# One block for recurrence, heads and first attention, with outer products on VectorE and the output product moved

**Profiler page.** The page is one execution under the profiler, slowest core; times in us unless marked ns, Lnnn a source line. Parts: engine busy times, 40 slices in busy tenths (PEclk is TensorE's granted clock), DMA queues, the critical chain, the costliest instruction groups (busy, mean ns, idle before and its releaser), DMA issues. The chain is left out here.

```text
span 1421.1 us, 22832 instructions; the slowest of 8 cores (1403.3 to 1421.1 us)
## 1 busy us (share of the span) xinstructions
PE 1249.7 (88%) x7758; PEld 749.1 (53%) x7758; DVE 943.8 (66%) x2033; ACT 641.7 (45%) x903; POOL 728.5 (51%) x748
## 2 busy tenths in 40 slices
PE   7778789999899898899989899888999998977886
PEld 3334345544457764445444687544544456864446
DVE  5866566689834576676996374857589844546764
ACT  5567455445434425454544344354455444223342
POOL 2614275576563255745767434367556654314551
PEclk8989899999999999899999998999999999986799
DMA  4001210000001223000000023210000001213001
GB/s 127 1 23 48 79 29 17 8 24 15 3 23 50 68 61 91 24 9 24 9 16 24 12 79 89 72 35 9 16 16 16 9 23 45 79 41 105 9 1 49
DMA packets 56946, 52.37 MB, mean 37 GB/s; under 512 B 10976, under 2 KB 45952, under 8 KB 56832
## 3 DMA queue, kind: packets, MB, share of 16 engines
q1 hardware_dynamic: 56832, 50.91, 13.0%
HBM read 32.58 MB, written 0.13 MB: 23 GB/s over the span
## 5 line engine op out<-in xcount | busy, mean ns | idle before, releaser
L1008 ACT ACTIVATE probs<-banks 128x768 f32<-128x768 f32 (+1 forms) x192 | 186.3, 970 | 213.1 <-PE banks L1080 197.6
L811 DVE TENSOR_TENSOR prob_sum<-prob_sum,probs 128x384 f32<-128x384 f32 (+1 forms) x192 | 191.8, 999 | 62.7 <-POOL probs L925 42.1
L937 POOL TENSOR_TENSOR prob_sum<-prob_sum,probs 128x384 f32<-128x384 f32 (+1 forms) x192 | 223.9, 1166 | 5.1 <-POOL prob_sum L937 4.9
L1100 PE MATMUL banks<-probs,values 128*64 128x512 f32 (+3 forms) x960 | 190.3, 494 | 0.0
L508 DVE TENSOR_REDUCE earlier<-banks 128x1 f32<-128x512 f32 x192 | 123.3, 683 | 65.7 <-PE banks L716 65.6
L944 POOL TENSOR_TENSOR mixed<-mixed,recip 128x512 f32<-128x512 f32 x48 | 62.7, 1306 | 175.1 <-ACT recip L613 175.1
L716 PE MATMUL banks<-kh,qh 64*128 64x512 f32 (+3 forms) x576 | 124.7, 397 | 28.3 <-DVE maxima L510 18.5
L1080 PE MATMUL banks<-qh,kh 64*128 64x512 f32 (+2 forms) x576 | 115.5, 414 | 33.6 <-ACT probs L1008 23.1
L925 POOL TENSOR_SCALAR_AFFINE_SELECT probs<-probs 128x256 f32<-128x256 f32 x168 | 89.5, 546 | 85.8 <-ACT probs L1008 85.5
L510 DVE CUSTOM_DVE_ANT_0 unused<-banks,causal 128x128 bf16<-128x128 f32 (+1 forms) x192 | 86.2, 486 | 66.9 <-PE banks L716 64.2
L459 POOL TENSOR_TENSOR swapped<-swapped,sin 128x512 f32<-128x512 f32 x64 | 86.9, 1358 | 76.1 <-DMA swapped<-raw 76.1
(11 more groups left out here) (269 smaller groups left out, 2484.7 us busy)
## 6 DMA issues: line engine op xcount, KB each, us to landing
swapped<-raw SPq DMA_DIRECT2D x272, 64.0 KB, 2.0
wgu<-in_wg_dram SPq DMA_DIRECT2D x56, 128.0 KB, 2.1
wgu<-in_wu_dram SPq DMA_DIRECT2D x56, 128.0 KB, 2.3
wd<-in_wd_dram SPq DMA_DIRECT2D x56, 128.0 KB, 2.4
wq<-in_wq_pairs_dram SPq DMA_DIRECT2D x4, 512.0 KB, 3.5
wo<-in_wo_pairs_dram SPq DMA_DIRECT2D x4, 512.0 KB, 3.9
shift_row<-maxrow SPq DMA_DIRECT2D x104, 2.0 KB
mixed<-in_x_dram SPq DMA_DIRECT2D x2, 256.0 KB, 3.8
```

Of the source, the lines that this page charges most:

```text
L811: dve.tensor_tensor(to, to, m.probs[s % PROBS][:, 0, column:column + HALF - q0], ALU.add).then_inc(m.s_add_v, 1)
L937: pool.tensor_tensor(to, to, m.probs[s % PROBS][:, 1, column:column + HALF - q0], ALU.add).then_inc(m.s_add_p, 1)
L1008: act.activation(to[:, :, q0:HALF], scores.rearrange("p (i q) -> p i q", i=2)[:, :, q0:HALF], ACT.Exp, scale=1.0 / math.sqrt(HD)).then_inc ...
L1100: mm = pe.matmul(heads[i * HD:(i + 1) * HD, q0:HALF], m.values[k_slot(kh)][:, (kt + x) % 4, g * HD:(g + 1) * HD], probs[:, i, column:colum ...
```

**Old kernel.**

- time, median of 3 (lowest, highest): 1414.13 us (1411.21 to 1416.42)
- profiled execution, its time / its span: 1423.04 us / 1421.1 us
- TensorE busy: 1249.7 us, 88%
- VectorE busy: 943.8 us, 66%
- ScalarE busy: 641.7 us, 45%
- GpSimd busy: 728.5 us, 51%

**Reference program.**

```python
xn = _layernorm(x)
x = x + branch(xn) + decoder(xn)

# branch: linear recurrence over 1024 tokens, 16 heads of 8x8 state, then full attention
def step(M, inp):
    g_t, k_t, v_t, q_t = inp
    M = g_t[..., None, None] * M + k_t[..., None] * v_t[..., None, :]
    return M, jnp.einsum('bhd,bhde->bhe', q_t, M)
Q = _l2norm(_lin(Hseq, Wq, bq)); K = _l2norm(_lin(Hseq, Wk, bk)); V = _lin(x, Wv, bv)
attn = softmax(einsum('bhqd,bhkd->bhqk', Q, K) * softplus(temp))
out = _lin(einsum('bhqk,bhkd->bhqd', attn, V), Wo, bo)

# decoder: 4 layers, T=1024, C=128, 16 query heads and 4 key heads of 64, 8 experts of 256
x = clip(res + attention(rms(x) * ln1), -100, 100)
x = clip(res + moe(rms(x) * ln2, top2), -100, 100)
```

**Modification.** The three blocks become one (`branch_block`), with semaphores of its own for each part. VectorE makes the outer product, reading the value rows from PSUM; ScalarE's copy of them is gone. The first key half of the heads is worked on during the last two pieces, ScalarE squares in place of VectorE, and key splits come before the rest. The last group's heads are copied to lasting tensors; their reciprocal and product are done in layer 0 (`branch_shares`), their rows are stored there (`branch_rows`), and the output product and the add to `own_sum` are done at the start of the last block. The projections of layer 0 are loaded once `seqT` is complete. Tensors are laid out anew so that the branch's and the decoder's can live in one block.

```diff
+def branch_shares(dve, m, part):
+    if part == 1:
+        dve.reciprocal(m.last_den[:, :], m.last_den[:, :]).then_inc(m.s_last_den, 1)
+    else:
+        dve.wait_ge(m.s_last_den, 1)
+        dve.tensor_tensor(m.last_heads[:, :], m.last_heads[:, :], m.last_den[:, :], ALU.mult).then_inc(m.s_last_den, 1)
+
+def branch_rows(sp, m):
+    sp.wait_ge(m.s_last_den, 2)
+    for j in range(4):
+        sp.dma_start(m.mixedT[P - 32 + AD * j:P - 32 + AD * (j + 1), :], m.last_heads[32 * j:32 * j + AD, :]).then_inc(m.s_mixedT, 16)
...
 # layer_block, SyncE and VectorE
+                if layer == 0 and v == WRING + 2:
+                    branch_rows(sp, m)
...
+                if layer == 0 and i in (1, 2):
+                    branch_shares(dve, m, i)
...
 # last_block, VectorE and TensorE
+            dve.wait_ge(m.s_wo, 1)
+            dve.tensor_tensor(m.own_sum[:, :, :], m.bank[0][:, 0:OWN].rearrange("p (t c) -> p t c", c=C), m.own_sum[:, :, :],
+                              ALU.add).then_inc(m.s_joined, 1)
...
+                else:
+                    pe.wait_ge(m.s_joined, 1)
...
+            pe.wait_ge(m.s_mixedT, 4 * 16)
+            for t in range(OWN_TILES):
+                mm = pe.matmul(m.bank[0][:, t * C:(t + 1) * C], m.mixedT[:, t * P:(t + 1) * P], m.w_branch_out[:, :], start=True, stop=True)
+            mm.then_inc(m.s_wo, 1)
...
 # recurrence: GpSimd and ScalarE before, VectorE after
-                pool.tensor_tensor(m.outer[i % 2][:, :], m.value_wide[i % 2][:, :], m.key_wide[i % 2][:, :],
-                                   ALU.mult).then_inc(m.s_outer, 1)
...
-                act.copy(m.value_wide[i % 2][:, :], m.bank[2][:, :]).then_inc(m.s_value_wide, 1)
...
+            def outer(i):
+                dve.wait_ge(m.s_value_ready, i + 1)
+                dve.wait_ge(m.s_key_wide, i + 1)
+                if i >= 2:
+                    dve.wait_ge(m.s_state, i - 1)
+                dve.tensor_tensor(m.outer[i % 2][:, :], m.bank[2][:, :], m.key_wide[i % 2][:, :], ALU.mult).then_inc(m.s_outer, 1)
...
+                dve.tensor_tensor_scan(m.state[:, j, half, :], m.decay[i % 3][:, :], m.outer[i % 2][:, :],
+                                       m.state[:, j, 0, HALF - 1:HALF] if half else 0.0,
+                                       ALU.mult, ALU.add).then_inc(m.s_state, 1)
+                if i + 1 < pieces:
+                    outer(i + 1)
...
 # TensorE, around the end of the recurrence
+                if i == pieces - 2:
+                    head(0)
+                if i == pieces - 1:
+                    head_sum(0)
+            gather(pieces - 1)
...
+            head(1)
+            split(0)
+            split(1)
+            head(2)
+            head_sum(1)
+            head_sum(2)
+            for n in range(2, len(JOBS)):
+                split(n)
...
 # end of the full attention
-            for i in range(2):
-                pe.wait_ge(m.s_scratch[i], 16 * 4 * groups // 2)
-            pe.wait_ge(m.s_probs, len(steps))
-            for t in range(OWN_TILES):
-                mm = pe.matmul(m.bank[0][:, t * C:(t + 1) * C], m.mixedT[:, t * P:(t + 1) * P], m.w_turned[:, 3, :], start=True, stop=True)
-            mm.then_inc(m.s_wo, 1)
+            act.wait_ge(m.s_pv, rounds)
+            act.copy(m.last_heads[:, :], m.bank[6 + (groups - 1) % 2][:, 0:OWN]).then_inc(m.s_stored, 1)
...
+            dve.stream_shuffle(m.last_den[:, :], m.last_heads[:, :], [AD] * 32).then_inc(m.s_recip, 1)
```

More of the change, by code:

```diff
@@ L1782, in decoder_tensors, with branch_tensors, recurrence_tensors @@
     m.one = m.sb("one", [P, P], F32R)
-def branch_weights(m):
+def branch_tensors(m):
+    m.stacker = m.sb("stacker", [P, 4, P])
+    m.splits = m.sb("splits", [P, 9])
+    m.w_turned = m.sb("w_turned", [C, 3, C])
+    m.b_col = m.sb("b_col", [P, 2])
+    m.b_row = m.sb("b_row", [P, 2, C])
+    m.scale = m.sb("scale", [P, 1 + AH])
+    m.row_shift = m.sb("row_shift", [P, 4])
+    m.qk = [m.sb(f"qk{i}", [P, n]) for i, n in enumerate((OWN, T))]
+    m.q_stack = [m.sb(f"q_stack{i}", [P, OWN], F32R) for i in range(4)]
+    m.key_stack = [m.sb(f"key_stack{i}", [P, T], F32R) for i in range(4)]
+    m.weights = [m.sb(f"weights{i}", [P, 2, HALF]) for i in range(4)]
+    m.den = [m.sb(f"den{i}", [P, OWN]) for i in range(2)]
+    m.shares_out = [m.sb(f"shares_out{i}", [P, OWN]) for i in range(2)]
+    m.v_ones = m.sb("v_ones", [P, TT, AH, 32])
+    m.same_head = m.sb("same_head", [P, P])
+    m.seqT = m.sb("seqT", [P, T])
+    m.own_seqT = m.sb("own_seqT", [P, OWN])
+    m.xT = m.mixed_room[:, 0:2 * HALF]
+    m.qk_square = [m.sb("qk_square0", [P, OWN]), m.mixed_room[:, 4 * HALF:6 * HALF]]
+    m.qk_norm = [m.sb("qk_norm0", [P, OWN]), m.mixed_room[:, 2 * HALF:4 * HALF]]
+def recurrence_tensors(m):
     m.w_twice = m.sb("w_twice", [C, STACKS, P])
@@ L1790, in branch_weights @@
     m.sum_rows = m.sb("sum_rows", [P, STATE_TILES, P])
[L1791 to L1796, removed]
     m.temps = m.sb("temps", [P, 1 + AH])
     m.bn, m.moments = m.sb("bn", [P, TT, 6]), m.sb("moments", [P, TT, 4])
+    m.scale_work = m.sb("scale_work", [P, 4, 1 + AH])
+    m.shift = m.sb("shift", [P, AH])
+    m.shift_rows = m.sb("shift_rows", [P, 4, 4])
     m.wide_room = m.mixed_room[:, 6 * HALF:10 * HALF]
     m.widen_loaded = m.wide_room.rearrange("p (k n) -> p k n", n=P)
+    m.stack = [m.sb(f"stack{i}", [P, T], F32R) for i in range(STACKS)]
+    m.gates = m.mixed_room[:, 2 * HALF:4 * HALF]
+    free = [m.wide_room[:, i * HALF:(i + 1) * HALF] for i in range(4)]
+    m.key_wide = [m.sb(f"key_wide{i}", [P, HALF]) for i in range(2)]
+    m.decay = [m.sb(f"decay{i}", [P, HALF]) for i in range(3)]
+    m.outer, m.read = free[0:2], free[2:4]
+    m.state = m.sb("state", [P, STATE_TILES, 2, HALF])
 def start_loads(sp, m, d):
@@ L1865, in input_normal @@
                           ALU.subtract, ALU.mult).then_inc(m.s_normal, 1)
[L1868 to L1882, removed]
@@ L1885, in recurrence_tensors @@
[L1885 to L1893, removed]
@@ L1896, in attention_tensors @@
[L1896 to L1904, removed]
-    pieces = 2 * STATE_TILES
+PARTS = (("key", 0), ("key", 1), ("query", 0))
+HEAD_BANKS, SUM_BANKS, V_BANKS = (5, 2, 3), (6, 4, 0), (0, 1)
+JOBS = [("key", g, 0) for g in range(4)] + [job for g in range(4) for job in (("key", g, 1), ("query", g, 0))]
@@ new lines, with columns, which, jobs_until @@
+JOB_BANKS = (6, 7, 5, 1, 2, 3, 1, 0, 6, 7, 5, 4)
+def columns(kind, half):
+    return slice(half * HALF, (half + 1) * HALF) if kind == "key" else slice(0, OWN)
+def which(kind):
+    return 1 if kind == "key" else 0
+def jobs_until(g):
+    return max(n for n, job in enumerate(JOBS) if job[1] == g) + 1
+def jobs_of_banks(*banks):
+    return max(n for n, bank in enumerate(JOB_BANKS) if bank in banks) + 1
+def full_attention_steps():
+    return [(g, kb, half) for g in range(AH // 4) for kb in range(0, TT, 2) for half in range(2)]
@@ L1910, in source, with branch_block @@
+def branch_block(nc, m, d):
+    pieces = 2 * STATE_TILES
+    steps = full_attention_steps()
+    groups, tiles = AH // 4, TT // 2
+    s_tile = m.pair_bank[0:2]
+    plan, rounds = FIRST_PLAN, len(steps) // 2
+    statics = Q_RING + 1
     def source(j, kind):
@@ L1915, in source, with part_of, bank_part, stack_part @@
         return 3 * group + (kind + 1) // 2 + (group and 1), (STATE_TILES // 2 if kind == 2 else 0) + j % (STATE_TILES // 2)
+    def part_of(tensors, x):
+        kind, half = PARTS[x]
+        return tensors[which(kind)][:, columns(kind, half)]
+    def bank_part(bank, kind):
+        return m.bank[bank][:, 0:HALF if kind == "key" else OWN]
+    def stack_part(n):
+        kind, g, half = JOBS[n]
+        return (m.key_stack if kind == "key" else m.q_stack)[g][:, columns(kind, half)]
     with nc.Block() as block:
@@ L1920, in _ @@
             start_loads(sp, m, d)
[L1921 to L1925, removed]
-            for tt in range(TT):
-                pe.wait_ge(m.s_normal, tt + 1)
-                mm = pe.transpose(m.bank[tt // HT][:, (tt % HT) * P:(tt % HT + 1) * P], m.x[:, tt // HT, tt % HT, :], m.ident[:, :])
-                if tt % 4 == 3:
-                    mm.then_inc(m.s_turn_x, 1)
-            pe.wait_ge(m.s_stack_weights, 2 * 16)
[L1932 to L1937, removed]
-                    t = slice(half * HALF, (half + 1) * HALF)
-                    mm = pe.matmul(m.pair_bank[(n + 1) % 4][:, t], m.w_twice[:, n, :], m.xT[:, t], start=True, stop=True)
-                mm.then_inc(m.s_stacked, 1)
[L1942 to L1945, removed]
-                return pe.matmul(m.bank[bank][:, :], m.widen[:, picker, :], m.stack[stack][:, half * HALF:(half + 1) * HALF],
-                                 start=True, stop=True)
[L1949 to L1991, removed]
@@ L1993, in _ @@
-        @block.gpsimd
-        def _(pool):
-            constants(pool, m)
-            pool.wait_ge(m.s_widen, 16)
```

(93 more changed lines are left out.)

645 lines of the change are left out of this document (323 added, 322 removed).

**Forecast.** VectorE's scan was taken to pace the recurrence, with larger terms at the serial seams. Savings of 0.7 + 0.5 + 9.6 + 6 - 1.5 = 15.3 us gave about 1399 us, 1.1% faster; range 1391 to 1407.

**Effect.** Change in run time: -1.5%.

The changed kernel takes 1392.97 us (median of 4 runs, 1391.62 to 1396.33), the kernel before 1415.07 us (median of 4, 1411.21 to 1416.42). The ratio is 0.9852, 95% interval 0.9831 to 0.9873: 22.1 us by the medians, 18 to 24 us by the interval. The forecast was 1399 us, a gain of 15.3 us.

A forecast was written before the change was run, and what follows sets the result against it.

The forecast's parts named there:

- The heads seam: Last read to first exponential, 27.1 us: removing both block boundaries and doing the first key half earlier leaves 17.5, saving 9.6 us.
- The end of the block: Last mix to first layer, 9.5 us: a copy, shuffle, last shift-row DMAs and boundary stay, about 3.5 us; saves 6 us.
- The recurrence: 16 pieces with VectorE doing scan, outer product and read: about 2.5 us each, 40 us in all; gains 0.7 us.
- The attention rounds: First score to last mix of the full attention: the prediction gave no term for a gain here.
- The start: Before the first scan of the recurrence: some 0.5 us saved.
- The moved work: Reciprocal, product and four DMAs in layer 0, two short products and an add in the last block: cost 1.5 us together.
- The strongest way to the other side: PSUM-bank waits about 1 us times 16, last block 3 us later, lower layer clock: 1422 us; slower given 0.03.

**Why the prediction was right in direction and range, and too small.**

The main cause of the 22.1 us is that two serial seams in the first 160 us of the kernel, in which the engines waited for one another, are shorter: 9.05 us between the last scan and the first attention score (27.88 to 18.83 us on the median core) and 6.8 us at the attention block's end (9.50 to 2.66 us). On the median core TensorE is idle for 21.8 us ahead of the layers in place of 43.2. With the merged block and its new order of the heads work alone the kernel was 8 us faster than before (ratio 0.9943, 0.9922 to 0.9964); putting the output product back at the block's end cost 7 us (ratio to before 0.9903 in place of 0.9852). The recurrence and the attention rounds add 3.8 and 3.5 us.

Point by point:

- *The heads seam, forecast 9.6 us.* Held: 9.05 us from scan to score, and 9.5 from last read to first exponential (27.1 to 17.6 us, with 17.5 forecast). The sum was closer than its terms. It had nine of the twelve splits (the products that part keys and queries into high and low) left after the last read, at 0.77 us each, 6.9 us, and 10.6 us for the rest. All twelve run after the last read (65.0 us on the slowest core): two beside other work, the last ten in one row from 73.6 to 81.9 us, 8.3 us. The rest took 9.3 us. That the total came out within 0.1 us is in part luck. Part of the gain is also clock: in the kernel before, the first four key passes behind the boundary took 3.53 us at a granted clock of 0.77, and at the 0.55 us a pass of the changed kernel they would have taken 2.2 (an estimate).
- *The end of the block, forecast 6 us.* 6.8 us. The forecast let 3.5 us stay (a copy, a shuffle, the last row transfers and the boundary); 2.66 did.
- *The recurrence, forecast 0.7 us.* This step failed in size: 3.8 us. The forecast took 1.22 to 1.3 us for a scan and 0.61 us for each product, about 2.5 us a piece. The term that was mis-sized is the scan: in the rows of the kernel before, the read that follows a scan waits for that very scan and starts 1.25 us behind its start. With the next piece's outer product set between scan and read, the steps are 1.14, 0.58 and 0.60, 2.32 us, and 2.34 on average over both halves: 0.16 us a piece under the forecast, 2.6 us in 16. The rest is the last piece, which has no outer product behind its scan (0.3 us), and that the old stretch was read on a core where it was 38.7 us (38.85 in the median). With that order turned (read first) the steps are 1.26, 0.61 and 0.78, and the stretch takes 40.08 us in place of 35.09: its piece of 2.67 us (40.08/15) is above even the forecast's 2.5. The Trainium skill's page "VectorE: DVE Perf Modes", section "The DRAIN you can't avoid", says that a semaphore after each of eight chained copies cost nothing extra, but also that a next operation that is not held back starts earlier. The trace agrees with the second: an instruction that needs nothing of its neighbour starts 0.08 us before the neighbour's record ends. On the first the measurement decides for scans and products of 128x512: the order with waits on the neighbour cost 0.33 us a piece, so what an instruction needs of the one just ahead of it does matter. The forecast also left out how the old 2.59 us came about, with GpSimd's multiply making seven or eight of the 16 scans 0.6 to 1.0 us longer; it took the old stretch as a whole, so that cost it nothing, but it hid why the gain was possible.
- *The attention rounds, forecast nothing.* This step was missing: 3.5 us. The store of a finished group moved from the start to the end of VectorE's round. In the old order shuffle, reciprocal and product, 2.6 us, stood ahead of the low parts, cosines and maxima, and TensorE waited up to 4.2 us for the maxima. With this one line moved in the kernel before, and nothing else, it ran at 1412.11 us, ratio 0.9969 (0.9955 to 0.9984), the wait fell from 3.6 to 5.0 us to 0.5 to 1.2 us, and the stretch from 51.44 to 48.63 us. With the line put back in the changed kernel the stretch rose from 47.91 to 50.96. So the line carries about 3 of the 3.5 us; the rest was not traced, but TensorE was also busy for 1.5 us less there (43.3 to 41.8 us), at a higher granted clock.
- *The start, forecast 0.5 us.* 1.1 us. With the outer products back on GpSimd the first scan began 1.0 us later, so nearly all of it is theirs.
- *The moved work (reciprocal and product in layer 0, output product and add in the last block), forecast a cost of 1.5 us.* Not seen. The product takes 1.15 us at the start of the last block, in which TensorE waits for VectorE's normalisation anyway and is idle for 3.2 us more. The premise, that TensorE is over 90% busy there, was an average over the layers; at that place it was idle for 7.0 us in the kernel before.
- *The strongest way to the other side* was a value product in a single PSUM bank that makes VectorE wait for TensorE in each piece. In the changed kernel VectorE has no such wait: it is busy for 36.93 of 37 us. Nor does the last block start later (TensorE's first product of the old work comes 4.37 us after VectorE's first instruction in both), and the clock over the first 320 us of the layers is 0.97 on the slowest core, where it was 0.96.

Added up, the forecast was 3.1 us short on the recurrence, 3.5 on the rounds, 0.8 and 0.6 on the end and the start, 1.5 for the moved work, and 0.5 long on the heads: 9 us, against 6.8 us by the timed medians. The 2 us between are inside the timing's interval; whether the long layers give them back was not settled.

**What to carry to other kernels.**

Size a chain of dependent work on one engine from rows in the same relation to their neighbour: here an independent instruction set between producer and consumer was worth 5.0 us in 16 pieces; without it the move to VectorE would have lost 1.2 us in the recurrence where it gained 3.8. In a diff with a large idea, price the moved lines too: which instruction does another engine wait for, and what now stands ahead of it in the same queue? And a small product at a block's end can go, as here, to the start of a later block where its engine waits anyway, which a share of busy time over the whole stage doesn't show.

**What the runs showed of the hardware.**

The granted TensorE clock differs by stretch in a way that wasn't looked for. In the kernel before, by the windows of core 3 (from and to, length, busy time of TensorE, weight loads, VectorE, ScalarE and GpSimd, then the clock, third from the end, DMA share and GB/s):

```profile
70.00:75.00 5.00, 3.15 (x5) 1.32 (x6) 2.08 (x2) 1.87 (x2) 2.07 (x1) 0.77 0.00 2
...
96.00:101.00 5.00, 3.06 (x28) 1.83 (x32) 2.34 (x4) 4.96 (x7) 2.35 (x7) 0.56 0.54 161
...
126.00:136.00 10.00, 6.51 (x58) 3.37 (x58) 8.04 (x20) 5.09 (x7) 3.08 (x3) 0.66 0.02 5
...
151.00:156.70 5.70, 1.19 (x4) 0.93 (x4) 0.42 (x1) 0.00 (x0) 0.00 (x0) 0.52 0.02 6
156.70:162.00 5.30, 5.20 (x22) 3.19 (x24) 2.35 (x9) 2.90 (x3) 0.41 (x1) 0.55 0.64 186
```

Each low stretch begins with or follows an idle one of TensorE: a block boundary at 70 and at 95, the wait for the maxima at 125.5, the row transfers at 147. A value near 0.5 is the lower of the two levels, 1.2 GHz. Not every idle stretch is followed by a low one: from 80 to 85 us TensorE was busy for 2.63 of 5 us, and the clock stayed at 1.00 up to the boundary at 95. In the changed kernel the recurrence and the heads run at 1.00, and the first 5 us of layer 0 at 0.66. It shows in the matrix products: the heads' key products took 3.53 us for four passes before, 0.88 us each, and the second key half's 1.10 us for two after, 0.55 us each.

The attention rounds have a longer form that comes on single cores. With the outer products on GpSimd, two cores of the same execution:

```profile
87.69:139.97 52.28, 46.79 (x427) 22.39 (x426) 29.78 (x63) 40.38 (x53) 16.95 (x12) 0.84 0.13 33
```

```profile
86.69:134.29 47.60, 41.71 (x427) 20.73 (x426) 30.18 (x63) 40.25 (x53) 16.82 (x12) 0.96 0.14 37
```

The same 427 passes take 46.8 us at clock 0.84 and 41.7 us at 0.96, and the stretch is 4.7 us longer, with waits for the maxima of only 1.6 and 1.1 us. Four of its eight cores were so, two with the output product at the block's end, four with the read ahead of the outer product, two in the kernel before with the store moved, and none in the profiles of the changed kernel and the kernel before. What decides it wasn't tried. It is the reason why the effect of the store's place is read from the wait, and not from the stretch alone.
